# Two of twenty batches of sorting scatters are issued in the next block, at its head

## The chip, the cores and the metric

One core of one Trainium2 chip. The time is the device time of one execution, in microseconds (us); a kernel's time is the median of its runs.

## The reference

A graph network of two layers on 3125 nodes with 256 features each, float32. What surrounds the change is the head of the second layer:

```python
xn = _layernorm(x)
# attention over 53125 edges: rows of queries, keys and values are read by edge
Q, K, V = (xn + 0.1 * query_emb) @ Wq + bq, ... @ Wk + bk, ... @ Wv + bv
x = x + gnn(Q[dst], K[src] + 0.2 * rel, V[src], segments=dst)
# linear attention over the nodes ("mixing")
    + einsum(softmax_over_nodes(xn @ W_k), xn @ W_v, xn @ W_q) @ W_out + b_out
# last part: a router that is itself a graph attention over other, unsorted edges
out = x + experts(_layernorm(x), gat(x, edge_index))      # 32768 edges and 3125 loops
```

The edges of the router aren't sorted. The kernel sorts them by destination, with a counting sort: for each edge it works out its place, and then scatters the record (source, destination) to that place in a table in HBM. This sort is spread over other stages, beside whose work it is done. Its table is first read in the last part.

## The kernel before

The program is a row of blocks (`nc.Block()`). In a block each engine has its own instruction stream, and at its end all engines meet: each runs a DRAIN, then waits for the others. Nothing of the next block starts ahead of that.

**The sort.** The edges come in 20 batches (NB) of 13 tiles (GB) of 128 edges. The class `Places` holds the steps for a batch n:

- `load_row` (L1302): SP loads the batch's destinations, 832 KB, into one of two buffers. It waits until the rank of batch n - 2 is ready.
- `rank` (L1356): DVE works out the places, with a small product on PE in between (`fetch`, L1311), writes places and records to tiles of their own for each batch, and raises the semaphore `ready` (L1354).
- `scatter` (L1375): POOL waits for `ready` of this batch and for the landing of batch n - 2's scatters, and then issues 13 indirect DMAs (L1381) of 128 records of 8 bytes each.

Batches 0 to 7 are ranked in the experts of the first layer, 8 and 9 (MID_RANKS = 8) in the projections, 10 to 19 in the mixing. The scatters of 0 to 5 go out where they are ranked, those of 6 and 7 in the normalization, those of 8 and 9 in the projections, those of 10 to 14 (up to LATE = 15) in the mixing, and those of 15 to 19 in `finish1`. That all scatters have landed is asked for at the end of `finish1` (`all_sent`, L1386).

**The blocks around the change,** in `layer1_graph` (L1468):

- `normalize` (block L164) makes xn and its transpose. POOL issues the scatters of batches 6 and 7 beside it.
- `project1` (block L1543) makes queries, keys and values, 25 tiles of 128 nodes. PE multiplies a tile (L1596, L1598), ACT copies queries and keys out of PSUM (L1611), DVE the values (L1625). After each tile POOL scatters its 128 queries of 1 KB twice (L1572), since a query's row stands twice in the table for later reads in pairs. After every fifth tile SP stores keys (L1557) and values (L1560), 640 KB each. There are five tiles of queries and keys in SBUF, so ACT waits for the scatters of five tiles before. DVE ranks batch 8 after tile 4 and batch 9 after tile 14. POOL issues their scatters after tiles 10 and 20, in the loop over tiles. At the end POOL waits until all query scatters have landed, and SP until its stores have.
- `mix1` (block L1659) is the mixing. SP loads four weights, for all of which PE waits (L1669 to L1672), and two rows. PE makes the keys' products (L1694), DVE takes their maximum (L1760), adds the output's bias to xn (L1771, 25 adds), ranks batches 10 to 14 while PE goes on with the context, and then adds the result to x (L1790), with a rank of batches 15 to 19 after every fifth tile. POOL has nothing in this block but the scatters of batches 10 to 14.
- `attend_edges` (block L1841) gathers keys, values and queries by edge.

Of the kernel before, what the change touches and what calls it, by code (L numbers as in the profile page):

```python
# [51 lines left out]
MID_RANKS = 8  # L52
# [3 lines left out]
LATE = 15  # L56
# [1469 lines left out]
def project1(nc, io, S, agg, sort):  # L1526


    with ExitStack() as stack:
# [9 lines left out]
        RANKS = {4: MID_RANKS, 14: MID_RANKS + 1}  # L1539
# [3 lines left out]
        with nc.Block() as block:  # L1543

            @block.sync
            def _(sp):
                for i, n in enumerate("qkv"):
                    sp.dma_start(w[:, :, i * D:(i + 1) * D],
                                 io[f"L1_gnn_W{n}"].rearrange("(k p) n -> p k n", p=128)).then_inc(loaded, 16)
                    sp.dma_start(bias[:, i * D:(i + 1) * D], io[f"L1_gnn_b{n}"].rearrange("(a n) -> a n", a=1)  # L1550
                                 .to_broadcast([3, D])).then_inc(loaded, 16)
                for i in range(3):
                    sp.dma_start(query[:, :, i],
                                 io["L1_gnn_query_emb"].rearrange("(k p) -> p k", p=128)).then_inc(loaded, 16)
                for g in range(NT // U):
                    sp.wait_ge(evacuated, U * (g + 1))
                    sp.dma_start(io["keys_values"][:, 0:D].rearrange("(t p) d -> p t d", p=P)[:, g * U:(g + 1) * U, :],  # L1557
                                 qk[:, :, D:2 * D]).then_inc(out, 16)
                    sp.wait_ge(v_out, U * (g + 1))
                    sp.dma_start(io["keys_values"][:, D:2 * D].rearrange("(t p) d -> p t d", p=P)[:, g * U:(g + 1) * U, :],  # L1560
                                 agg[:, g * U:(g + 1) * U, 0:D]).then_inc(v_sent, 16)
                    if g in (1, 3):
                        sort.load_row(sp, io, MID_RANKS + 2 + g // 2)
                sp.wait_ge(out, 16 * (NT // U))
                sp.wait_ge(v_sent, 16 * (NT // U))

            @block.gpsimd
            def _(pool):
                for t in range(NT):
                    pool.wait_ge(evacuated, t + 1)  # L1570
                    for i in range(2):
                        pool.indirect_dma_start(  # L1572
                            out=io["queries"], out_offset=bass.IndirectOffsetOnAxis(ap=S.query_row[:, i, t:t + 1], axis=0),
                            in_=qk[:, t % U, 0:D], in_offset=None, bounds_check=QROWS - 1,
                            oob_is_err=False).then_inc(scattered[t % U], 16)
                    if t - 6 in RANKS:
                        sort.scatter(pool, io, RANKS[t - 6])
                for u in range(U):
                    pool.wait_ge(scattered[u], 32 * (NT // U))

# [49 lines left out]
def mix1(nc, io, S, xn, sort):  # L1630
# [5 lines left out]
    FIRST = MID_RANKS + 2  # L1636
    TURN_RANKS = {5 * i + 2: FIRST + i for i in range(5)}
    ADD_RANKS = {5 * i + 3: FIRST + 5 + i for i in range(5)}
    with ExitStack() as stack:
# [19 lines left out]
        with nc.Block() as block, ExitStack() as ps:  # L1659
# [7 lines left out]
            @block.sync  # L1667
            def _(sp):
                sp.dma_start(w[:, :, :], io["L1_mix_W_qkv"].rearrange("(k p) n -> p k n", p=128)).then_inc(loaded, 16)  # L1669
                sp.dma_start(wqT[:, :], io["L1_mix_W_q_T"]).then_inc(loaded, 16)  # L1670
                sp.dma_start(wout[:, :], io["L1_mix_W_out"]).then_inc(loaded, 16)
                sp.dma_start(bout[:, :], io["L1_mix_b_out"].rearrange("(a n) -> a n", a=1)  # L1672
                             .to_broadcast([3, D])).then_inc(loaded, 16)
                sp.dma_start(beta, io["L1_gnn_beta"].rearrange("(a n) -> a n", a=1)
                             .to_broadcast([3, D])).then_inc(rows_in, 16)
                sp.dma_start(bo, io["L1_gnn_bo"].rearrange("(a n) -> a n", a=1)
                             .to_broadcast([P, D])).then_inc(rows_in, 16)
                for n in range(FIRST + 2, NB):
                    sort.load_row(sp, io, n)
                sp.wait_ge(lifted, NT)  # L1680
                sp.dma_start(io["xn"].rearrange("(t p) d -> p t d", p=P), xn[:, :, :]).then_inc(xn_out, 16)
                sp.wait_ge(xn_out, 16)

            @block.gpsimd
            def _(pool):
                for n in range(FIRST, LATE):
                    sort.scatter(pool, io, n)

            @block.tensor
# [1156 lines left out]
```

## Time and profile before

| what | us |
|---|---|
| median of 3 runs | 2918.88 |
| lowest, highest | 2918.35, 2928.01 |
| the profiled execution | 2935.89 |
| its span, from the first to the last instruction | 2934.2 |
| PE busy | 1464.5 |
| DVE busy | 1752.0 |
| ACT busy | 1044.3 |
| POOL busy | 1804.3 |

Times in the rows are microseconds from the start of the profiled span; durations of single operations in the answers by line are in nanoseconds. PE is TensorE, DVE VectorE, ACT ScalarE, POOL GpSimd and SP SyncE. A q behind an engine's name (POOLq) is its sequencer: waits, moves, branches and DRAINs, which don't count as busy. L12 is line 12 of the kernel. In a line in order of time, the bracket gives how long the engine was idle ahead of the instruction and what ended this; "issue" is time in which it waited for nothing that the profile shows. A sequencer runs ahead of its engine, so a DRAIN can begin long before the engine's last work is done; its end is what counts.

### The profile page before, as it was taken

Reading aid. Unit: us, or ns where it says so; the run is one execution under the profiler, and the core shown is the slowest. Engines: PE = TensorE matmul, PEld = TensorE weight load, DVE = VectorE, ACT = ScalarE, POOL = GpSimd, SP = SyncE. Lnnn points to the kernel's source line nnn. Section 1 sums busy time; section 2 is a strip of 40 time slices with the busy share of each in tenths; the row PEclk is TensorE's granted clock in tenths of the full one; section 3 lists DMA queues with packets and bytes.
Section 4 is the critical chain, followed back from the end, with each engine's and each line's share of the span. In section 5 each row is a group of like instructions: output and inputs, shape, how many; then the busy total and the mean of one; then the engine's idle time right before and its main releaser. Section 6 shows DMA issues by size and latency. Waiting matters only on the chain. (4 is left out here: it accounts for less than half of the span.)

```text
span 2934.2 us, 25753 instructions
## 1 busy us (share of the span) xinstructions
PE 1464.5 (50%) x6497; PEld 1023.9 (35%) x6497; DVE 1752.0 (60%) x4075; ACT 1044.3 (36%) x3114; POOL 1804.3 (61%) x1824
## 2 busy tenths in 40 slices
PE   5774347612659278473332333323317499950092
PEld 3332235411635123352222222222205377740071
DVE  6666668657565242577999999999957300002815
ACT  3443224320113011102667666677634123310030
POOL 2777647775376446275777777777737577775030
PEclk8776557655579579685555555555556699985596
DMA  7765436651367214126888888888851210000101
GB/s 233 268 201 193 148 123 213 200 170 54 123 199 209 72 56 144 47 65 183 278 279 274 273 276 280 279 275 277 272 169 29 55 10 9 10 9 7 54 4 44
DMA packets 188198, 444.89 MB, mean 152 GB/s; under 512 B 46795, under 2 KB 104441, under 8 KB 181095
## 3 DMA queue, kind: packets, MB, share of 16 engines
q0 software_dynamic: 96096, 241.88, 28.2%
q1 hardware_dynamic: 82389, 192.69, 18.2%
q10 hardware_dynamic: 9586, 8.93, 0.9%
q8 instruction: 42, 0.69, 0.1%
q14 instruction: 85, 0.70, 0.1%
HBM read 289.33 MB, written 164.17 MB: 155 GB/s over the span
## 5 line engine op out<-in xcount | busy, mean ns | idle before, releaser
L359 POOL DMA_INDIRECT graph_agg<-s_table,graph_src x416 | 427.1, 1027 | 214.5 <-issue 105.5
L1862 POOL DMA_INDIRECT ae_kv<-s_keys_values,graph_src x416 | 400.7, 963 | 146.1 <-issue 111.6
L1919 ACT ACTIVATE ae_kv<-ae_kv,ae_arg 128x64 f32<-128x64 f32 x1664 | 402.7, 333 | 1.7
L2399 POOL DMA_INDIRECT a_ring<-s_gat,a_ring_i x281 | 269.0, 957 | 98.2 <-issue 83.8
L700 DVE SCALAR_TENSOR_TENSOR f_sums<-f_sums,graph_keep,graph_agg 128x256 f32<-128x256 f32 x416 | 202.0, 486 | 168.9 <-ACT graph_agg L548 157.8
L1877 PE MATMUL ae_p_t<-ae_types_bf,ae_pick 52*64 52x512 bf16 x104 | 65.6, 630 | 465.9 <-ACT ae_hotT L1904 454.9
L1381 POOL DMA_INDIRECT s_sorted<-sort_z_record,sort_z_place_i x195 | 206.4, 1058 | 117.0 <-issue 57.6
L1867 POOL DMA_INDIRECT all_xnT<-s_queries,graph_pair_row x208 | 202.5, 974 | 63.4 <-issue 63.4
L1891 PE MATMUL ae_p_r<-ae_rel,ae_hotT 64*128 64x64 f32 x832 | 190.7, 421 | 76.4 <-ACT ae_hotT L1906 76.4
L548 ACT ACTIVATE graph_agg<-graph_agg,edge_w 128x256 f32<-128x256 f32 x416 | 175.1, 497 | 132.1 <-DMA graph_agg<-s_table,graph_src 132.1
L2430 DVE COPY f_values<-a_ring 128x384 f32 (+2 forms) x18 | 11.4, 632 | 347.4 <-DMA a_ring<-s_gat,a_ring_i 347.4
L2644 PE MATMUL a_p_hidden<-all_xnT,a_w 128*128 x640 | 188.2, 441 | 60.1 <-DVE a_b_parts L130 60.1
L1891 PEld LDWEIGHTS ae_p_r<-ae_rel,ae_hotT 64*128 64x128 f32 x832 | 181.2, 327 | 102.2 <-ACT ae_hotT L1906 101.7
L1877 PEld LDWEIGHTS ae_p_t<-ae_types_bf,ae_pick 52*64 52x64 bf16 x104 | 12.8, 123 | 498.8 <-ACT ae_hotT L1904 481.8
L2658 PE MATMUL a_p_out<-a_w,a_hid 128*128 128x256 f32 x800 | 186.2, 382 | 0.3 <-ACT a_hid L2688 0.3
L2001 DVE SCALAR_TENSOR_TENSOR ae_sums<-ae_sums,graph_keep,ae_kv 128x256 f32<-128x256 f32 x364 | 177.7, 488 | 13.0
L2644 PEld LDWEIGHTS a_p_hidden<-all_xnT,a_w 128*128 128x128 f32 x640 | 123.9, 194 | 112.8 <-issue 63.0
L2658 PEld LDWEIGHTS a_p_out<-a_w,a_hid 128*128 128x128 f32 x800 | 150.3, 190 | 24.2 <-issue 4.0
L2688 ACT ACTIVATE a_hid<-a_p_hidden,a_b 128x384 f32<-128x384 f32 (+1 forms) x160 | 75.6, 524 | 213.0 <-PE a_p_hidden L2644 212.9
L1960 DVE TENSOR_TENSOR ae_kv<-ae_p_k,all_xnT 128x2048 f32<-128x2048 f32 x52 | 119.2, 2292 | 1.8
L1963 DVE TENSOR_REDUCE ae_score<-ae_kv 128x32 f32<-128x2048 f32 x52 | 118.9, 2287 | 1.8
L1958 DVE TENSOR_TENSOR ae_p_k<-ae_kv,ae_p_r 128x2048 f32<-128x2048 f32 x52 | 119.3, 2294 | 0.0
(614 smaller groups left out, 3363.1 us busy)
## 6 DMA issues: line engine op xcount, KB each, us to landing
s_sums<-ae_sums SPq DMA_DIRECT2D x52, 1040.0 KB, 5.5
s_sums<-f_sums SPq DMA_DIRECT2D x104, 512.0 KB, 3.0
sort_z_row<-in_edge_row SPq DMA_DIRECT2D x20, 832.0 KB, 4.9
s_queries<-in_x SPq DMA_DIRECT2D x3, 3200.0 KB, 13.4
s_slots<-e_rows SPq DMA_DIRECT2D x14, 512.0 KB
e_rows<-s_slots SPq DMA_DIRECT2D x14, 512.0 KB
s_outs<-e_made_y ACTq DMA_DIRECT2D x14, 512.0 KB, 3.6
graph_agg<-s_table,graph_src POOLq DMA_INDIRECT x416, 3.1
```

The costliest lines, as they stand in the source:

```text
L359: pool.indirect_dma_start(out=rows[:, n % WR, j, :], out_offset=None, in_=io["table"], in_offset=bass.IndirectOffsetOnAxis(ap=S.src[:, t:t ...
L548: ins = a.activation(row, row, ACT.Copy, scale=S.w[:, t:t + 1])
L700: step(v.scalar_tensor_tensor(sums[:, n % WR, j, :], before, S.keep[:, t:t + 1], rows[:, n % WR, j, :], ALU.mult, ALU.add))
L1381: pool.indirect_dma_start(out=io["sorted"], out_offset=bass.IndirectOffsetOnAxis(ap=self.placed(n)[:, j:j + 1], axis=0), in_=self.recorded ...
L1862: pool.indirect_dma_start(out=kv[:, n % AR, j, :], out_offset=None, in_=io["keys_values"], in_offset=bass.IndirectOffsetOnAxis(ap=S.src[:, ...
L1867: pool.indirect_dma_start(out=pair[:, n % AR, j, :], out_offset=None, in_=io["queries"].rearrange("(r two) d -> r (two d)", two=2), in_off ...
L1891: mm = pe.matmul(p_r[n % 2][:, j * HD:(j + 1) * HD], hotT[:, n % 2, j * P:(j + 1) * P], rel[:, :], start=True, stop=True)
L1919: ins = a.activation(part, part, ACT.Copy, scale=arg[:, n % 2, h, j + 1:j + 2])
L2001: walk(v.scalar_tensor_tensor(sums[:, g, j, 0:D], sums[:, g, j - 1, 0:D], S.keep[:, t:t + 1], kv[:, r, j, D:2 * D], ALU.mult, ALU.add))
L2399: pool.indirect_dma_start(out=ring[:, i, j, :], out_offset=None, in_=io["gat"], in_offset=bass.IndirectOffsetOnAxis(ap=ring_i[:, i, j:j + ...
L2644: mm = pe.matmul(p_hidden[ch % 2][:, at:at + hi - lo], w1[:, k, ch * 128:(ch + 1) * 128], S.xnT[:, k, bass.ds(t0 * P + lo, hi - lo)], star ...
L2658: mm = pe.matmul(p_out[0:P, u * D:(u + 1) * D], hid[:, ch % 2, u * P:(u + 1) * P], w2[:, ch, :], start=False, stop=(ch % NCH1 == NCH1 - 1) ...
```

## The change

The scatters of batches 8 and 9, 26 indirect DMAs, are no longer issued in the loop over tiles of the projections. POOL issues them in the mixing's block, ahead of those of batch 10. The rest (the ranks, the row loads, the waits in `scatter`) stays where it is.

```diff
@@ project1, POOL
                             out=io["queries"], out_offset=bass.IndirectOffsetOnAxis(ap=S.query_row[:, i, t:t + 1], axis=0),
                             in_=qk[:, t % U, 0:D], in_offset=None, bounds_check=QROWS - 1,
                             oob_is_err=False).then_inc(scattered[t % U], 16)
-                    if t - 6 in RANKS:
-                        sort.scatter(pool, io, RANKS[t - 6])
                 for u in range(U):
                     pool.wait_ge(scattered[u], 32 * (NT // U))
@@ mix1, POOL
             @block.gpsimd
             def _(pool):
-                for n in range(FIRST, LATE):
+                for n in range(MID_RANKS, LATE):
                     sort.scatter(pool, io, n)
```

FIRST is MID_RANKS + 2, that is 10. The function that both call:

```python
def scatter(self, pool, io, n):
    pool.wait_ge(self.ready, n + 1)
    if n >= 2:
        pool.wait_ge(self.sent[n % 2], 16 * GB * (n // 2))
    for j in range(GB):
        pool.indirect_dma_start(
            out=io["sorted"], out_offset=bass.IndirectOffsetOnAxis(ap=self.placed(n)[:, j:j + 1], axis=0),
            in_=self.recorded(n)[:, j, :], in_offset=None,
            bounds_check=GN - 1, oob_is_err=False).then_inc(self.sent[n % 2], 16)
```

## Rows read from the trace of the kernel before

**Rows 1.** The page, part 1: busy time and share of the span.

```profile
PE 1464.5 (50%) x6497; PEld 1023.9 (35%) x6497; DVE 1752.0 (60%) x4075; ACT 1044.3 (36%) x3114; POOL 1804.3 (61%) x1824
```

**Rows 2.** The line of the projections' block, L1543: engine, operation, duration ns, first and last start.

```profile
L1543 ACTq DRAIN  x1: 627/627/627, 1164.6 to 1164.6; - x1
...
L1543 SPq DRAIN  x1: 7/7/7, 1171.1 to 1171.1; - x1
...
L1543 POOLq DRAIN  x1: 6251/6251/6251, 1187.3 to 1187.3; - x1
```

**Rows 3.** POOL in order of time: start, duration, engine, line [idle before, releaser].

```profile
1098.34 0.98 POOL L1572 DMA_INDIRECT s_queries<-p_qk,graph_query_row  x1 [1.13 <-ACT p_qk L1611]
...
1115.21 0.98 POOL L1381 DMA_INDIRECT s_sorted<-sort_z_record,sort_z_place_i  x1 [0.30 <-issue]
...
1175.71 0.99 POOL L1572 DMA_INDIRECT s_queries<-p_qk,graph_query_row  x1 [0.30 <-issue]
...
1184.74 0.99 POOL L1572 DMA_INDIRECT s_queries<-p_qk,graph_query_row  x1 [0.30 <-DMA s_queries<-p_qk,graph_query_row]
...
1233.88 1.18 POOL L1381 DMA_INDIRECT s_sorted<-sort_z_record,sort_z_place_i  x1 [48.15 <-DVEq L1354]
```

**Rows 4.** ACT in order of time, copies of query tiles.

```profile
1096.97 0.60 ACT L1611 ACTIVATE p_qk<-p_p_qk 128x512 f32<-128x512 f32 x1 [2.91 <-PE p_p_v L1598]
...
1164.56 0.60 ACT L1611 ACTIVATE p_qk<-p_p_qk 128x512 f32<-128x512 f32 x1 [2.90 <-PE p_p_v L1598]
```

**Rows 5.** Line L1308 (SP's row loads) within 1233 to 1320.

```profile
DMA to landing us min/median/max: 4.1/4.3/5.3
```

**Rows 6.** SP and PE in order of time, the mixing's head.

```profile
1193.82 0.37 SPq L1669 DMA_DIRECT2D x_w<-in_L_mix_W_qkv  x1
...
1197.87 14.01 PE L1694 MATMUL x_p_k<-all_xnT,x_w 128*128 128x512 f32 x28 [33.35 <-DMA x_bout<-in_L_mix_b_out]
```

**Rows 7.** The line of the mixing's block, L1659, as in rows 2.

```profile
L1659 POOLq DRAIN  x1: 25519/25519/25519, 1309.0 to 1309.0; - x1
...
L1659 DVEq DRAIN  x1: 432/432/432, 1345.1 to 1345.1; - x1
```

**Rows 8.** Line L1572 (query scatters) within 1087 to 1091, then 1175 to 1186.

```profile
DMA to landing us min/median/max: 4.6/4.9/5.2
...
DMA to landing us min/median/max: 2.3/2.4/2.5
```

**Rows 9.** Last scatters of three other blocks, and the DRAINs of two of them.

```profile
1048.32 0.98 POOL L1381 DMA_INDIRECT s_sorted<-sort_z_record,sort_z_place_i  x1 [0.30 <-issue]
...
L164 POOLq DRAIN  x1: 17756/17756/17756, 1033.8 to 1033.8; - x1
...
1325.91 0.99 POOL L1381 DMA_INDIRECT s_sorted<-sort_z_record,sort_z_place_i  x1 [0.30 <-issue]
...
2304.31 0.99 POOL L1381 DMA_INDIRECT s_sorted<-graph_late_record,graph_late_place  x1 [0.30 <-issue]
...
L2059 POOLq DRAIN  x1: 7557/7557/7557, 2308.9 to 2308.9; - x1
```

**Rows 10.** DVE in order of time, the tile after each rank.

```profile
1103.70 0.42 DVE L1625 COPY graph_agg<-p_p_v 128x256 f32<-128x256 f32 x1 [3.06 <-PE p_p_v L1598]
...
1143.55 0.42 DVE L1625 COPY graph_agg<-p_p_v 128x256 f32<-128x256 f32 x1 [4.66 <-PE p_p_v L1598]
```

**Rows 11.** Windows: busy us by engine, PEclk, DMA share, GB/s.

```profile
1167.00:1168.00 1.00, 0.00 (x0) 0.00 (x0) 0.00 (x0) 0.00 (x0) 0.69 (x2) 0.50 1.02 327
```

**Rows 12.** DVE in order of time: the adds L1771, and L1331 of three ranks.

```profile
1215.35 8.47 DVE L1771 TENSOR_TENSOR n2x_xn<-n2x_xn,x_fold 128x256 f32<-128x256 f32 x25
...
1226.00 0.50 DVE L1331 TENSOR_TENSOR sort_z_parts<-sort_counts,sort_z_parts 128x325 bf16<-128x325 f32 x1
...
1234.61 0.50 DVE L1331 TENSOR_TENSOR sort_z_parts<-sort_counts,sort_z_parts 128x325 bf16<-128x325 f32 x1
...
1243.48 0.50 DVE L1331 TENSOR_TENSOR sort_z_parts<-sort_counts,sort_z_parts 128x325 bf16<-128x325 f32 x1
```

## The prediction

> **What bounds the kernel now.** I read the page first: no engine is busy for more than 61% of the span [rows 1], so shares of busy time decide nothing, and the page's chain that ended last lies in the last block and says nothing of the place of the edit. The kernel is a row of blocks, and at the end of each all engines meet: each runs a DRAIN, then an EVENT_SEMAPHORE. The time is a sum of block lengths, and a change is worth what it takes off the engine that arrives last. So the second view is the line of the projections' block, L1543, with its DRAINs [rows 2]: ACT is through at 1165.2 us, SP, which waits for the landing of its stores, at 1171.1, POOL at 1187.3 + 6.25 = 1193.55. SP issues the first load of the mixing at 1193.82 [rows 6]. POOL is last by 22 us.
>
> The third view is POOL in order of time [rows 3]. At first POOL follows ACT: at 1098.34 it had waited 1.13 us for ACT's copy of a query tile. At 1115.21 the 13 scatters of batch 8 begin, later those of batch 9, and from there to 1185.7 none of its rows shows a wait beyond the 0.30 us between two issues. It is simply behind: ACT began its last copy at 1164.56 [rows 4], and the last query scatter ends at 1184.74 + 0.99 = 1185.73.
>
> In the mixing's block POOL is idle before its first scatter, at 1233.88, for 48.15 us [rows 3]; 40.06 us of that lie in the block. The mixing ends with DVE: its DRAIN ends at 1345.5, POOL's at 1309.0 + 25.5 = 1334.5 [rows 7]. So POOL has 11.0 us to spare at the end, and 40 at the head.
>
> **The change, part by part.**
>
> 1. *Taken from the projections.* 26 scatters. Seven steps from 1175.71 to 1184.74 are 9.03 us, 1.29 each [rows 3]; 26 of them are 33.5 us of POOL. Not all is won, as POOL then waits for ACT. It needs 2 x 1.29 = 2.58 us for a tile, and ACT, which waited 2.90 us for PE and copied for 0.60, delivers one per 3.50 us [rows 4], so POOL keeps up. Its first scatter of a tile began 0.77 us after ACT's copy ended (1096.97 + 0.60 to 1098.34; rows 3, 4). The last copy ends at 1165.16, so the last pair starts at 1165.93 and 1167.22 and ends at 1168.2: **17.5 us earlier** than today.
>
> 2. *The landing and the DRAIN behind it.* The query scatters at the end of today's block land 2.3 to 2.5 us after their issue; a pair that went out while SP's store of keys ran took 4.6 to 5.2 us [rows 8]. The last pair will now run beside that store, so POOL's last wait ends near 1167.2 + 4.9 = 1172.1, and SP's, today before 1171.1, moves by little. Then comes POOL's DRAIN. It ends 7.8 us after the end of the last scatter here; 2.3 us in the block ahead, with 26 scatters (1049.30 to 1051.56); 7.6 us in the mixing, with 65 (1326.90 to 1334.52); and 11.2 us in the block that issues 25 gathers and the 65 late scatters (2305.30 to 2316.46) [rows 2, 7, 9]. I don't know what sets it. With 50 scatters, paced and not in one burst, this block would lie on a straight line between 26 and 65 at 2.3 + 5.3 x 24/39 = 5.6 us: 1173.8. The block ends at the later of this and the landings, from 1172.1 to 1179.4. I take 1174.5, a little above the line, since the landings come late. Against 1193.55 that is **19.0 us** off the projections (14.2 to 21.5).
>
> 3. *PE in the projections.* POOL doesn't hold it: with POOL furthest behind it still made a tile per 3.50 us [rows 4]. What can differ is the tile after each rank, for which DVE waited 3.06 us the first and 4.66 us the second time [rows 10]. Nothing of the change touches that, and it may fall either way: 0, with 1.6 us to each side.
>
> 4. *Added at the mixing's head.* The 26 scatters start some 0.7 us into the block. They take 26 x 1.29 = 33.5 us, or 37.4 at the mean step that scatters have beside DVE's ranks (64 steps from 1233.88 to 1325.91, 1.44 each; rows 3, 9). Batch 10, the next in the queue, is ready 40.06 us in, so it is delayed by nothing, with 2 to 6 us to spare. Were it delayed, POOL's 11.0 us at the end would cover it; what covers all of this is DVE's path through the mixing, and with that 11 us shorter POOL's end would show. **0 us.** The waits in front of batches 8 and 9 are for batches 6 and 7, sent before the projections; batch 10 waits for the landing of batch 8, issued 17 us and more earlier.
>
> 5. *Beside what they now run.* At the head SP loads the weights, from 1193.82, and PE starts at 1197.87 [rows 6]. PE's granted clock was at its lower level, 1.2 GHz, already at 1167 to 1168, 3 us after its last matmul [rows 11], so a shorter idle of some 14 us leaves PE no warmer: 0. Row loads of 832 KB beside scatters land in 4.1 to 5.3 us [rows 5], so the loads aren't held by much; I take 0.3 us (0 to 1.5). On DVE, the step from one rank to the next is 8.61 us from 1226.00 to 1234.61, mostly without scatters, and 8.87 from there with them, 3% more [rows 12]. For the reductions and the 8.47 us of adds that now run beside scatters, 13 us together, that is 0.4 us; I take 0.2 (0 to 9.7, the upper end from a rival below).
>
> **Sum.** -19.0 + 0.3 + 0.2 = **-18.5 us**. The profiled execution took 2935.89 us around its span of 2934.2, 17.0 us more than the median of 2918.88; all terms are absolute and hold for either: 2917.4 for a profile like this one, 2918.9 - 18.5 = **2900.4 us** for the median. What this measurement can tell from no change is about 0.5%, here 14.6 us, so the forecast stands only 4 us beyond it. The case's own range is 2896 to 2904.5. Behind the mixing nothing changes: the gathers of the next block start when it ends, and the landing of the sorting scatters is only asked for in a block that ends at 2316.
>
> **Rivals.**
>
> *The DRAIN stays long.* At the 11.2 us of rows 9 the projections end at 1179.4, and the sum is -14.2 + 0.5 = -13.7: 2905.2, within 0.5%. For it: the cause is unknown and the tail is 7.8 us in this very block. Against: that block had the longest burst of scatters, and the change takes the burst out. Chance 0.11.
>
> *DVE's adds are held by scatters.* The 25 adds of L1771 start 21.5 us into the block (1215.35; rows 12), when 12.7 us of scatters are still to come. If an add could only run in the 0.30 us between two scatters, these 12.7 us would hold 12.7 x 0.30 / 1.29 = 3.0 us of adds, and 5.5 us would follow: 18.2 instead of 8.5 us, +9.7 on DVE's path, so 2910.1, within 0.5%. Against: the rank's TENSOR_TENSOR with two operands in SBUF takes 0.50 us beside scatters (1234.61) as without (1226.00) [rows 12]. Chance 0.06. The Trainium skill (SBUF — State Buffer, Who interferes with whom) has it as a rule: a VectorE instruction with two SBUF inputs contends with a GpSimd instruction that reads SBUF, and the one that issued first blocks the other fully. By that rule the sum would be about -9 us; the row of the rank doesn't bear it out for these scatters.
>
> *Slower: the weight loads are held behind the scatters.* Place: the four loads that PE waits for at the mixing's head. If they landed only when the 26 scatters were through, 34.2 us into the block, PE would start then instead of at 4.05 us: +30.2, so 2930.6. It decides from a delay of 19 us on. Against: the row loads beside scatters, 5.3 us at most [rows 5]. Chance 0.03.
>
> *No effect.* Something that the trace hides ends the projections late anyway, or a lower clock in the mixing takes the gain back: 2918.9. Rows 2 leave no such engine. Chance 0.04.
>
> **The numbers.** Forecast 0.76, DRAIN long 0.11, adds 0.06, no effect 0.04, slower 0.03. Faster by over 0.5% needs more than 14.6 us: nearly all of the forecast's case (0.72) and a third of the first rival's, 0.76 together. Slower by over 0.5%: 0.04, the last rivals and what I haven't thought of. Within 0.5%: 0.20. The range goes from 2894 (landings and DRAIN over at 1172.1, PE's 1.6 us won, and 1.5 for how medians scatter) to 2910 (the adds).
>
> **What would show it.** Right: L1543's POOL DRAIN ends at 1172 to 1177; POOL waits about 1 us for ACT before each tile up to the last; the mixing begins 17 to 21 us earlier and lasts 152.0 us as now, with 26 scatters from its head and a short idle before batch 10. Step 1 fails if the last query scatter ends later than 1170; step 2 if the DRAIN ends more than 8 us behind it; step 4 if POOL has no wait left before batch 10; step 5 if PE's first matmul comes over 5.5 us into the mixing or the 25 adds take over 10 us. The whole is wrong if the mixing is longer by more than 5 us.

## The result and the profile after

| | us |
|---|---|
| before, median of 12 runs | 2922.09 (2914.95 to 2944.34) |
| changed, median of 12 runs | 2902.80 (2895.13 to 2916.53) |
| ratio, 95% interval | 0.9922 (0.9905 to 0.9940) |
| the changed kernel's profiled execution | 2899.4, span 2897.7 |

The change makes the kernel faster by 0.8%. The ratio times 2922.09 is -22.8 us (-27.8 to -17.5); the medians differ by 19.3. The forecast of -18.5 us lies in that interval.

The program is a row of blocks, so I compared the two traces block by block, from one meeting of the engines to the next:

| block | before | after | difference |
|---|---|---|---|
| experts of the first layer, L995 | 287.3 | 277.4 | -9.9 |
| projections, L1543 | 142.0 | 123.9 | -18.1 |
| mixing, L1659 (after: L1657) | 152.0 | 151.7 | -0.3 |
| all others together | | | -8.2 |

The two spans differ by 36.5 us, more than the change is worth. 18.4 of it lie in the two blocks that the diff touches. The 9.9 of L995 are chance: the same code took 283.7 to 288.1 us there in the ten profiles taken later, the changed kernel's second one (286.4) among them. So the size of the effect is read from two blocks and from medians, never from two spans. Even the two blocks vary by chance: the changed kernel's second profile (e9_after_again, below) gives them 128.5 and 153.5 us, 12.1 less than before in place of 18.4.

The line of the projections' block after the change, columns as in rows 2:

```profile
L1543 ACTq DRAIN  x1: 626/626/626, 1152.0 to 1152.0; - x1
...
L1543 SPq DRAIN  x1: 7/7/7, 1158.4 to 1158.4; - x1
...
L1543 POOLq DRAIN  x1: 4127/4127/4127, 1158.8 to 1158.8; - x1
```

POOL is still last, now at 1158.8 + 4.13 = 1162.93, but only 4.5 us behind SP, where it was 22.4 behind [rows 2]. Its DRAIN took 4.13 us instead of 6.25. ACT and then POOL, in order of time:

```profile
1151.94 0.60 ACT L1609 ACTIVATE p_qk<-p_p_qk 128x512 f32<-128x512 f32 x1 [2.91 <-PE p_p_v L1596]
```

```profile
1153.31 0.98 POOL L1572 DMA_INDIRECT s_queries<-p_qk,graph_query_row  x1 [1.23 <-ACT p_qk L1609]
1154.60 0.98 POOL L1572 DMA_INDIRECT s_queries<-p_qk,graph_query_row  x1 [0.30 <-issue]
1164.25 0.98 POOL L1381 DMA_INDIRECT s_sorted<-sort_z_record,sort_z_place_i  x1 [8.67 <-issue]
...
1197.26 1.60 POOL L1381 DMA_INDIRECT s_sorted<-sort_z_record,sort_z_place_i  x1 [0.30 <-issue]
1204.38 1.20 POOL L1381 DMA_INDIRECT s_sorted<-sort_z_record,sort_z_place_i  x1 [5.51 <-DVEq L1354]
```

Before, POOL had no wait from 1115.21 to the end of the block, as the prediction read [rows 3]. Now it waits 1.23 us for ACT ahead of every pair up to the last: it isn't behind any more. The last scatter ended 21.17 us after ACT began its last copy (1185.73 - 1164.56, rows 3 and 4); now 1155.58 - 1151.94 = 3.64 us. At 1164.25 the moved scatters begin, 1.1 us into the mixing, and they are over at 1198.86. POOL is then idle for 5.51 us until batch 10 is ready: the idle stretch of 48.15 us at the mixing's head [rows 3] has taken them all.

The head of the mixing, SP and then PE, in order of time:

```profile
1163.15 0.37 SPq L1667 DMA_DIRECT2D x_w<-in_L_mix_W_qkv  x1
...
1164.56 1.24 SPq L1670 DMA_DIRECT2D x_bout<-in_L_mix_b_out  x1
```

```profile
1168.10 14.01 PE L1692 MATMUL x_p_k<-all_xnT,x_w 128*128 128x512 f32 x28 [16.19 <-DMA x_bout<-in_L_mix_b_out]
```

PE starts 4.95 us into the block, where it was 4.05 [rows 6], so the loads cost 0.9 us here. In the ten other profiles, all with scatters beside the loads, it is 4.3 to 5.4. DVE's adds and the mixing's end:

```profile
1185.65 8.47 DVE L1769 TENSOR_TENSOR n2x_xn<-n2x_xn,x_fold 128x256 f32<-128x256 f32 x25
```

```profile
L1657 POOLq DRAIN  x1: 25261/25261/25261, 1278.9 to 1278.9; - x1
...
L1657 DVEq DRAIN  x1: 432/432/432, 1314.1 to 1314.1; - x1
```

The 25 adds run from 1185.65 to 1194.12, wholly beside scatters, and take 8.47 us as before [rows 12]. What does take longer on DVE is the first operation of the rank that follows, in the kernel before and then in the changed one:

```profile
1224.57 1.03 DVE L1325 TENSOR_SCALAR sort_z_row_lo<-sort_z_row 128x1664 int32<-128x1664 int32 x1
```

```profile
1194.87 1.24 DVE L1325 TENSOR_SCALAR sort_z_row_lo<-sort_z_row 128x1664 int32<-128x1664 int32 x1
```

That is 0.21 us. DVE still ends the block, at 1314.5, with POOL through at 1304.2: 10.3 us to spare, 11.0 before [rows 7].

### The profile page after: what moved, and what is told of

It reads as the page before. It is cut to its first block and busy times, and to the rows that moved or that the text cites. A ratio compares the mean times of both kernels' runs of the same rounds, so it can differ in the third digit from the quotient of the medians.

```text
span 2897.7 us, 25730 instructions
## 1 busy us (share of the span) xinstructions
PE 1443.5 (50%) x6474; PEld 1014.7 (35%) x6497; DVE 1756.9 (61%) x4075; ACT 1044.0 (36%) x3114; POOL 1797.5 (62%) x1824
## 5 line engine op out<-in xcount | busy, mean ns | idle before, releaser
L1961 DVE TENSOR_REDUCE ae_score<-ae_kv 128x32 f32<-128x2048 f32 x52 | 119.0, 2288 | 1.8
```

## The experiments

All edits are against the changed kernel. "Before" is the kernel before, run on the same chip. The runs are in five parts: where the batch sits in the loop, how much the mixing's head can take, what the DRAIN is, why PE pauses, and what can be won next.

**1. One batch back, early or late.** Each batch alone costs POOL 13 x 1.29 = 16.8 us, wherever it stands. If the gain is the backlog that the block's end shows, batch 8 after tile 10 is worked off in the 14 tiles that follow, and batch 9 after tile 20 isn't.

```diff
 # e1_only9: only batch 9 is moved
+                    if t == 10:
+                        sort.scatter(pool, io, MID_RANKS)
-                for n in range(MID_RANKS, LATE):
+                for n in range(MID_RANKS + 1, LATE):
 # e2_only8: only batch 8 is moved
+                    if t == 20:
+                        sort.scatter(pool, io, MID_RANKS + 1)
-                for n in range(MID_RANKS, LATE):
+                for n in (MID_RANKS, *range(FIRST, LATE)):
```

> Batch 8's 13 scatters stay in the projections, after tile 10; only batch 9's move to the mixing's head. My theory: what counts is how far POOL is behind ACT after the last tile. POOL gains 0.92 us per tile on ACT and more in the pauses of the two ranks, so the 17.9 us of a batch after tile 10 are made up by tile 24. Adding up the changed kernel's own tile times gives a last query scatter 0.7 us later than in the changed kernel: projections 123.9 + 0.7 = 124.6 us, 17.4 us off the kernel before. Rival (each batch is worth half): 132.9 us, 9 us off.

> The opposite: batch 9's scatters stay in the projections, after tile 20; only batch 8's move. Theory: four tiles after tile 20 can't make up 16.8 us; the same addition gives a last query scatter 13.7 us later than in the changed kernel: projections 137.5 us, 4.4 us off the kernel before. Rival (half each): 132.9 us. The two runs together: theory 17.4 and 4.4, rival 9 and 9. The mixing 151.7 us in both.

With only batch 9 moved: median 2910.81 of 6 runs beside 2924.88, ratio 0.9955 (0.9935 to 0.9976). With only batch 8 moved: 2918.66 of 10, ratio 0.9983 (0.9955 to 1.0010), no difference that can be told. Theory (17.4 and 4.4 us off) and rival (9 and 9) both lie within these intervals, so it is the rows that decide. The last tile in e1_only9, then in e2_only8, ACT's copy and POOL's last scatter:

```profile
1165.00 0.60 ACT L1611 ACTIVATE p_qk<-p_p_qk 128x512 f32<-128x512 f32 x1 [2.90 <-PE p_p_v L1598]
...
1167.66 0.99 POOL L1572 DMA_INDIRECT s_queries<-p_qk,graph_query_row  x1 [0.30 <-DMA s_queries<-p_qk,graph_query_row]
```

```profile
1159.91 0.60 ACT L1611 ACTIVATE p_qk<-p_p_qk 128x512 f32<-128x512 f32 x1 [2.91 <-PE p_p_v L1598]
...
1176.15 0.99 POOL L1572 DMA_INDIRECT s_queries<-p_qk,graph_query_row  x1 [0.30 <-DMA s_queries<-p_qk,graph_query_row]
```

With batch 8 in the loop POOL's last scatter ends 1168.65 - 1165.00 = 3.65 us behind the start of ACT's last copy, the 3.64 of the changed kernel: a batch after tile 10 leaves no backlog. With batch 9 in the loop it is 1177.14 - 1159.91 = 17.23 us: 13.6 of the 17.5 us are that one batch. So the same 13 scatters put the last query scatter off by nothing or by 13.6 us, by their place. To the end of POOL's DRAIN, which grew by 1.06 us in either place (part 3), it is 1.3 or 13.0 us more than in the changed kernel.

The block lengths say a second thing. e2_only8 had 137.8 us for the projections, 137.5 expected. e1_only9 had 129.7 instead of 124.6, with ACT's last copy 117.3 us into the block, where it is 112.9 in the profiles before and after. Those 4.4 us come back below. The mixing took 152.1 us in e1_only9 and 148.8 in e2_only8, with 151.7 expected in both. Over the eight profiles in which DVE ends the mixing and ranks ten batches there, it takes 148.8 to 153.5: a few us between two profiles say nothing.

**2. More scatters at the mixing's head.** Both kernels scatter old records a second time, to the same places: batches 6 and 7 (26 more) or 6 alone (13 more), ahead of batch 8.

```diff
 # e3_extra26; e6_extra13 has (6,) and 208
+                for n in (6, 7):
+                    for j in range(GB):
+                        pool.indirect_dma_start(... sort.placed(n)[:, j:j + 1] ...).then_inc(again, 16)
                 for n in range(MID_RANKS, LATE):
                     sort.scatter(pool, io, n)
+                pool.wait_ge(again, 416)
```

> The changed kernel, and ahead of batch 8 at the mixing's head the scatters of batches 6 and 7 once more (the same records to the same places). A dose for the claim that POOL's idle head and its 10.5 us to spare at the end cover the moved scatters. Theory: 52 scatters take 67 us from 0.7 us into the block, batch 10 is ready at 41.2, so POOL's work is 26.5 us late and its DRAIN ends at 167.7 us instead of 141.2; DVE's end stays at 151.5. The mixing lasts 168 us, 16 more. Rival A (scatters hold DVE or the loads, beside POOL's own time): DVE's DRAIN itself ends later than 155. Rival B (there is more slack than that): under 158 us.

> The changed kernel, and ahead of batch 8 at the mixing's head the scatters of batch 6 once more: half the dose of the 52. With 52 at the head the mixing lasted 170.7 us and POOL's DRAIN ended it, while DVE's DRAIN ended at 148.9 us; the 117 scatters came every 1.39 us. Theory: 104 scatters x 1.39 + 0.9 + 8 (landing and DRAIN) = 153.5 us, just past DVE's 149 to 151.5, so the mixing lasts 153 us, 2 more than the changed kernel. Rival (POOL's excess costs in proportion): half of 19.0, 161 us.

26 more: median 2926.71 of 8 runs, ratio 1.0001 (0.9982 to 1.0021), so the whole gain is gone. 13 more, a single run: 2909.47 us. The mixing took 170.7 and 154.7 us, where it is 151.7. Its line, first with 26 more, then with 13 more:

```profile
L1657 POOLq DRAIN  x1: 22757/22757/22757, 1324.6 to 1324.6; - x1
L1657 DVEq DRAIN  x1: 432/432/432, 1325.3 to 1325.3; - x1
```

```profile
L1657 POOLq DRAIN  x1: 24937/24937/24937, 1299.5 to 1299.5; - x1
...
L1657 DVEq DRAIN  x1: 432/432/432, 1318.9 to 1318.9; - x1
```

These blocks begin at 1176.8 and 1169.9. DVE ends 148.9 and 149.4 us in, no later than in the changed kernel (151.4): the scatters don't slow it. POOL ends 170.6 and 154.5 us in. The first 13 put POOL's end 13.5 us later (141.0 to 154.5), as the 5.51 us of idle ahead of batch 10 took up some of their 18 or so; they cost 3 us, what was over the 10.3 us to spare. The next 13 cost their full 16 us. So the 26 moved scatters lie on the near side of the knee, the dose from which more work starts to cost, and don't lengthen the block.

**3. The DRAIN.** The prediction left open what sets its length, between 2.3 and 11.2 us behind the last scatter. Two runs ask: does POOL's wait for the landings have a part in it, and does the number of scatters?

```diff
 # e4_sp_waits: SP waits for the landing of the query scatters, POOL doesn't
+                for u in range(U):
+                    sp.wait_ge(scattered[u], 32 * (NT // U))
...
-                for u in range(U):
-                    pool.wait_ge(scattered[u], 32 * (NT // U))
 # e5_one_query: one of the two scatters of each tile
-                    for i in range(2):
+                    for i in range(1):
...
-                    pool.wait_ge(scattered[u], 32 * (NT // U))
+                    pool.wait_ge(scattered[u], 16 * (NT // U))
...
-                        a.wait_ge(scattered[t % U], 32 * (t // U))
+                        a.wait_ge(scattered[t % U], 16 * (t // U))
```

e5_one_query leaves the second copy of every query's row unwritten.

> The changed kernel, but SP and not POOL waits for the landing of the query scatters at the projections' end, so that POOL's DRAIN can begin right after the last issue. It tells what the DRAIN's 7.35 us behind the last scatter's end are. Theory A (time that runs from the last scatter, whoever waits): DRAIN still ends 7.3 us behind it, projections 123.9 us as now. Theory B (work of 4.1 us that begins when the DRAIN is reached): it begins about 1.5 us behind the last scatter or earlier and ends 3.2 us sooner, projections 120.7, and then SP's waits end the block.

> The changed kernel with one scatter of each query tile instead of two (left out: the second copy of every query in the table, so half of its rows hold old data). In the runs so far the DRAIN of POOL at the projections' end, where POOL reaches it after its last wait, lasted 4127 ns with 50 indirect DMAs in the block, 5189 with 63 (twice), 6251 with 76, and 7557 in the block with 92: 81.7 ns for each and 42 ns. Theory: 25 of them give 25 x 81.7 + 42 = 2084 ns. Rival (the lengths go with the bytes scattered or with how far POOL is behind): the 26 sorting scatters that the series differs by move 1 KB each and the queries 128 KB, so halving the queries' bytes gives something else, and no backlog, as in the changed kernel, leaves 4127.

e5_one_query, a single run: 2919.99 us. The number asked for was the length of POOL's DRAIN, 2084 ns by the theory. In L1543 of e5_one_query:

```profile
L1543 POOLq DRAIN  x1: 2086/2086/2086, 1181.4 to 1181.4; - x1
```

In L1543 of e1_only9, and in L2057 (`finish1`) of the changed kernel:

```profile
L1543 POOLq DRAIN  x1: 5189/5189/5189, 1172.1 to 1172.1; - x1
```

```profile
L2057 POOLq DRAIN  x1: 7557/7557/7557, 2273.9 to 2273.9; - x1
```

Where POOL has waited for its last landings and comes to the DRAIN with nothing to do, the DRAIN lasts by how many indirect DMAs the block issued:

| indirect DMAs of the block | DRAIN, ns | in |
|---|---|---|
| 25 | 2086 | e5_one_query |
| 50 | 4127 | the changed kernel, e8, e9, e10 |
| 63 | 5189 | e1, e2, e7 |
| 76 | 6251 | before [rows 2] |
| 92 (2 for one row, 25 gathers, 65 scatters) | 7557 | `finish1`, before [rows 9] and after |

That is a straight line, (6251 - 2086) / 51 = 81.67 ns for each and 44 ns beside, through 92 as well (44 + 92 x 81.67 = 7558). In the blocks of the kernel before in which POOL issues nothing its DRAIN took 34 to 53 ns. When the scatters were issued makes no difference: those after tile 10 in e1_only9 count as much as those after tile 20 in e2_only8. So 2.12 of the 18.1 us that the change takes off the projections are the shorter DRAIN.

e4_sp_waits had a median of 2909.10 of 7 runs, ratio 0.9942 (0.9922 to 0.9962). POOL reached the DRAIN early, and it ended 5.55 us behind the last scatter's end, between the 4.1 of one theory and the 7.3 of the other. POOL, not SP, still ended the block, which took 127.2 us, as ACT's last copy came late (117.8 us in). From ACT's last copy to the end of POOL's DRAIN it was 9.2 us instead of 11.0 in the changed kernel, so overlapping the landing wait with the DRAIN is worth 1.8 us there. The line above doesn't give the 5.55, nor the 6.4 to 8.9 us behind the last of 65 to 117 scatters in the mixing, where the DRAIN also begins early. What sets those stays open.

**4. PE's pauses.** The row of e1_only9's late copy led here. After each rank the copies of ACT stand further apart than 3.50 us, as PE waits for DVE to be done with the rank. The changed kernel was run again, unaltered (e9_after_again), and with the rank's small product one tile earlier in PE's order:

```diff
 # e8_fetch
-                    if t - 3 in RANKS:
-                        sort.fetch(pe, RANKS[t - 3], p_g)
+                    if t - 2 in RANKS:
+                        sort.fetch(pe, RANKS[t - 2], p_g)
```

> The changed kernel once more, unaltered. Its first profile had the first layer's experts at 277.4 us where the kernel before and seven experiments have 285.3 to 288.1, in code that is the same in all. If that is chance, this profile has 285 to 288 there, and the part that belongs to the change stays: POOL's last query scatter ends 3.64 us after ACT's last copy begins, the DRAIN lasts 4127 ns, the mixing 151 to 152 us. The projections last 124 to 130 us, by how often PE's clock falls in the ranks' pauses. If the 277 came with the change, it is there again.

> The changed kernel, with only PE's small product of a rank one tile earlier in the projections (after 2 tiles instead of 3). Theory: DVE waited 4.15 us for this product and with that held the values' copies, so that PE stood for 2.4 us after each rank and its clock fell in some runs: gaps of 6.7 to 9.5 and 8.3 to 9.5 us between ACT's copies instead of 3.5. With the wait gone ACT's copies after a rank come within 5 us of the last, and its last copy starts at 105 to 108 us in the block instead of 112.8 (118.6 where the clock fell). Projections 117 us, 7 to 12 off. Rival (the pause comes from DVE's rank itself, 8.6 us, which three buffers can't bridge): under 2 us off.

e9_after_again: 2909.82 of 10 runs beside 2927.93 of 13, ratio 0.9935 (0.9911 to 0.9958), which repeats the result. In its profile the experts took 286.4 us, the last query scatter ended 3.65 us behind ACT's last copy and the DRAIN lasted 4127 ns, all as expected; the mixing took 153.5 us where 151 to 152 were expected. e8_fetch: 2900.68 of 5 runs beside 2918.68, ratio 0.9920 (0.9891 to 0.9949). PE after the first rank, in the changed kernel's first profile, then in its second:

```profile
1087.51 1.95 PE L1594 MATMUL p_p_qk<-p_w,all_xnT 128*128 128x512 f32 x4 [2.43 <-DVE graph_agg L1623]
```

```profile
1096.88 3.75 PE L1594 MATMUL p_p_qk<-p_w,all_xnT 128*128 128x512 f32 x4 [2.43 <-DVE graph_agg L1623]
```

The windows ahead of the pause and behind it, columns as in rows 11 (the last but two is the granted clock), in the first profile, then in the second:

```profile
1084.00:1085.00 1.00, 1.00 (x28) 0.81 (x27) 0.00 (x0) 0.60 (x1) 0.50 (x1) 1.00 0.10 37
1087.50:1089.40 1.90, 1.90 (x5) 0.66 (x5) 0.52 (x2) 0.00 (x0) 0.50 (x1) 1.00 0.25 88
```

```profile
1093.40:1094.40 1.00, 1.00 (x28) 0.81 (x27) 0.00 (x0) 0.60 (x1) 0.47 (x1) 1.00 0.08 29
1096.90:1100.50 3.60, 3.60 (x4) 1.12 (x4) 0.49 (x2) 0.00 (x0) 0.47 (x1) 0.50 0.13 44
```

The pause is the same 2.43 us, and ahead of it the granted clock is 1.00 (2.4 GHz) in both. Behind it, it is 1.00 in the first profile and 0.50 (1.2 GHz) in the second, and the four products take 1.95 or 3.75 us. In the first profile the two gaps between ACT's copies behind a rank are 6.7 and 8.3 us, the last copy stands 112.8 us into the block, and the block took 123.9 us. In the second they are 9.2 and 9.3 us, 117.4 and 128.5. Of the 4.6 us between them, 3.5 stand behind the two ranks and 1.0 ahead of ACT's first copy (20.7 and 21.7 us into the block), where PE's first products took longer. Over the nine profiles with this PE order the last copy is at 112.8 to 118.7, and the first profile of the changed kernel and e3_extra26, whose projections are the same code, are its two ends: 5.8 us from chance. With the earlier product (e8_fetch) both gaps are 4.2 us, the last copy is at 107.4 and the block takes 118.5 us, with 117 expected, ahead of a mixing of 149.8. The time doesn't show these 5.4 to 11.2 us: the ratio of 0.9920 is that of the changed kernel, 0.9922 and 0.9935, and the intervals are too wide to tell such a gain from none.

**5. What can be won next.** If the projections' DVE and the mixing's POOL have room, more ranks can move from the mixing, which DVE bounds, to the projections. Both kernels rank four batches there, after tiles 3, 8, 13 and 18, with the earlier product. e7_four_ranks scatters batch 8 after tile 9; e10_four_ranks leaves all scatters to the mixing's head.

```diff
+MORE = 4
-        RANKS = {4: MID_RANKS, 14: MID_RANKS + 1}
+        RANKS = {5 * i + 3: MID_RANKS + i for i in range(MORE)}
-                    if g in (1, 3):
-                        sort.load_row(sp, io, MID_RANKS + 2 + g // 2)
+                    if g < MORE:
+                        sort.load_row(sp, io, MID_RANKS + 2 + g)
-                    if t - 3 in RANKS:
-                        sort.fetch(pe, RANKS[t - 3], p_g)
+                    if t - 2 in RANKS:
+                        sort.fetch(pe, RANKS[t - 2], p_g)
-    FIRST = MID_RANKS + 2
+    FIRST = MID_RANKS + MORE
-    ADD_RANKS = {5 * i + 3: FIRST + 5 + i for i in range(5)}
+    ADD_RANKS = {5 * i + 3: FIRST + 5 + i for i in range(NB - FIRST - 5)}
-                for n in range(FIRST + 2, NB):
+                for n in range(14, NB):
 # in e7_four_ranks alone
+                    if t == 9:
+                        sort.scatter(pool, io, MID_RANKS)
-                for n in range(MID_RANKS, LATE):
+                for n in range(MID_RANKS + 1, LATE):
```

> A version that should beat both. The ranks of batches 10 and 11 are made in the projections too (after tiles 3, 8, 13, 18), PE makes a rank's small product one tile earlier, and of all these only batch 8 is scattered in the projections (after tile 9); 9 to 14 at the mixing's head. Theory: DVE ends the mixing, so two ranks less take 2 x 8.6 = 17 us off it, less what PE then ends itself: 134 to 139 us. In the projections each rank held PE for 2.4 us and more where the clock fell; with the product a tile earlier PE is not held, so four ranks cost no more than two did: 117 to 124 us. Together 17 to 23 us under the changed kernel's 275.6, and 20 us off the time. Rival (PE is the mixing's bound): the mixing stays above 147.

> The version with four ranks in the projections, and batch 8's scatters too at the mixing's head. In the version that scattered batch 8 in the projections POOL fell behind and held ACT through the ring of five query tiles (waits of 5.6 and 7.0 us), and the projections took 122.7 us. Theory: with these 13 scatters gone ACT's last copy starts at about 107.5 us as in the run with the earlier product alone, and the projections take 117 to 119 us. The mixing has 91 scatters ahead of its end; POOL's DRAIN ended at 115 us there with 78, now at 115 + 17.6 = 132.6, just inside DVE's 133.5: mixing 134 us. Together 251 to 253 us, 4 to 6 less than that version's 256.5 and 23 less than the changed kernel's 275.6. Rival (POOL now ends the mixing): mixing 137 us and more, no gain over that version.

e7_four_ranks: 2893.13 of 4 runs beside 2918.68, ratio 0.9902 (0.9869 to 0.9935); projections 122.7, mixing 133.8. POOL fell behind again, and ACT waited 7.0 and 5.6 us for free query tiles. Its ratio's interval overlaps that of the changed kernel. **e10_four_ranks: 2884.65 of 4 runs beside 2927.93, ratio 0.9858 (0.9835 to 0.9881),** faster than both kernels of the case; projections 119.0, mixing 135.8, together 254.8 where 251 to 253 were expected. The end of its mixing:

```profile
L1658 POOLq DRAIN  x1: 24490/24490/24490, 1274.7 to 1274.7; - x1
...
L1658 DVEq DRAIN  x1: 454/454/454, 1299.4 to 1299.4; - x1
```

POOL ends at 1299.2 and DVE at 1299.9: the slack of 10 us is used up. PE ends there too, at 1299.4, so a fifth batch moved this way would have three ends to show; no run tries it.

## Why the prediction held, and where it was off

*The frame* (sum of block lengths; POOL last by 22 us) held: the two blocks give -18.4 us in the profiles, against -18.5. That the two numbers are so near is luck. Step 2 took 0.9 us too much and step 5 put 0.5 on a block that became 0.3 shorter, which nearly cancel, and the changed kernel's second profile gives -12.1.

*Step 1* was right: the last query scatter comes 17.5 us earlier against ACT's last copy, by 21.17 - 3.64. It was to end at 3.64 us behind it, and did.

*Step 2* was mis-sized. It put the block's end 6.3 us behind the last scatter's end; it came 7.35 us behind it (1162.93 - 1155.58), so the term was 18.1 in place of 19.0. What failed was the line drawn through ends behind other blocks' last scatters (2.3 us for 26, 7.6 for 65), which mixed two things. One is the wait for the landing of the last pair, 3.2 us here (1155.58 to 1158.8) and 1.6 in the burst of before (1185.73 to 1187.3). The other is a DRAIN that goes by the number of indirect DMAs, 4.13 us for 50. The first rival, the DRAIN that stays at 11.2 us, is refuted by the same rows.

*Step 3* had its value right in this pair of profiles and its bounds too narrow. ACT's last copy stood 112.9 us into the block before and 112.8 after, so the term was 0. PE's pause behind each rank was 2.43 us in both. POOL did hold ACT before the change, though not PE, which is what the step said:

```profile
1136.94 0.60 ACT L1611 ACTIVATE p_qk<-p_p_qk 128x512 f32<-128x512 f32 x1 [7.52 <-DMA s_queries<-p_qk,graph_query_row]
```

That copy waited for a query scatter that POOL could only issue behind those of batch 8. But the bracket was 1.6 us to each side, and the same code gives 5.8. Most of that is PE's granted clock after a pause, which the step looked past. There is a consequence which is argued, not shown: before the change POOL was behind from batch 8 on, so that a late tile after the second rank fell into its backlog; now ACT's last copy sets the end and the tile counts in full. The changed kernel's two profiles (123.9 and 128.5 us) fit the second half of this; the kernel before has only one.

*Step 4* was right, and is shown by the two doses: 5.51 us idle before batch 10 (2 to 6 forecast), and the cover, DVE's path, held. Its 0 us is known no better than the mixing's spread of 148.8 to 153.5 us allows.

*Step 5*: the loads held PE back by 0.9 us, where 0.3 was taken, within its bound of 1.5. The adds and reductions cost 0.0 us where 0.2 was taken. The 0.2 came up elsewhere: the 3% that the step spread over all of DVE's work, 8.87 against 8.61 us from rank to rank, sit in the one operation L1325 (1.03 us in the first of these two steps, 1.29 in the second), and the first one after the adds took 0.21 us longer. The block became shorter by 0.3 instead of longer by 0.5. The rival that adds wait for gaps between scatters is refuted by the 8.47 us, and by e3_extra26, where DVE wasn't late with 26 more scatters. Beside the adds it was the scatters that took longer, 1.04 to 1.13 us each instead of 0.98. The Trainium skill (SBUF — State Buffer, Who interferes with whom) says that a VectorE instruction with two SBUF inputs contends with a GpSimd instruction that reads SBUF, and also that a probe saw `tensor_copy` stall DMAs but `tensor_tensor` not. The prediction named the first alone; the adds, which kept their 8.47 us, agree with the second.

*The rivals "weight loads held" and "no effect"* fall by PE's start at 4.95 us and by the ratio's interval.

*The median.* The forecast was 2900.4, made against 2918.88. Against the 2922.09 of the longer series it would be 2903.6. The few us between the -18.4 of the two blocks and the -22.8 of the ratio lie within its interval of 10 us, and nothing here assigns them.

## What to carry to other kernels

Where engines meet at the end of a block, ask which arrives last, and how far behind it was falling at that point: the same 13 scatters cost 1.3 us after tile 10 and 13.0 after tile 20. An idle stretch takes moved work for nothing until the slack at the end of the block is used up, and a dose beyond the change (26 more, 13 more) finds that knee. After a gain like this the bound changes hands: here an earlier product for PE took 5 us and more off the projections in the profile, though the time of the whole doesn't show it, and moving two further ranks took another 13.5 us off the two blocks (268.3 us in e8_fetch, 254.8 in e10_four_ranks), which it does.

## What the hardware showed that I had not expected

- POOL's DRAIN at the end of a block lasted 44 ns and 81.67 ns for each indirect DMA issued in the block (25, 50, 63, 76, 92 of them), although POOL had waited for its last ones to land, and whenever in the block they were issued. In a block with few other ends to wait for, 26 scatters fewer are 2.1 us.
- After a pause of PE of 2.43 us the granted clock was 1.00 in one execution and 0.50 in another of the same code, and four matmuls took 1.95 or 3.75 us; behind two such pauses that was 3.5 us between the two profiles.
- Scatters stood 1.29 us apart in the projections. In the mixing, beside DVE's work, it was about 1.4 us, with a single one up to 1.60 us (0.98 alone). DVE's adds beside them kept their 8.47 us, but its L1325, a TENSOR_SCALAR on 128x1664, took up to 1.29 us instead of 1.03.
